# Eight softmax buffers used in place, a lag of three slots, and other homes for four small jobs in a cross-attention and feed-forward kernel

## The chip, the cores and the metric

The kernel runs on one core of one Trainium2 chip. The time is that of the device, from the first to the last instruction of the launch and what the launch adds around it, in microseconds (us). Lower is better. All arithmetic is float32; products that need the precision are made of three fp32r products (low x high, high x low, high x high).

## The reference

Two batches of 2048 tokens of width 512, cross-attention to 128 context tokens with 16 heads of 32, then a feed-forward layer. Both take a layer normalisation without gain or bias, and both add to x:

```
x = x + xattn(layernorm(x), ctx, mask)   # q = x Wq' + bq ; k, v from ctx ; softmax(q k'/sqrt(32) masked) v Wo' + bo
x = x + ffn(layernorm(x))                # relu(x W1 + b1) W2 + b2, inner width 2048
```

## The kernel before, in words

The 4096 tokens are cut into eight blocks of 512 tokens (four tiles of 128). Phase one is attention, block after block, with the result x2 written to DRAM. Phase two is the feed-forward, again block after block, with all weights resident. Each engine has a program of its own, written out by hand and tied to the others by semaphores; an engine does its instructions strictly in their order.

**A block of attention** is 16 slots. Unit u = 4c+j is head j of head group c for all four tiles. In slot 4c TensorE computes the scores of all four units of group c into four PSUM banks (L506). VectorE adds the mask and finds the row maximum, from PSUM to the tile `sc` (function `copy`, L856). ScalarE takes the exponential from `sc` to `pr` (`exps`, L692). VectorE inverts the row sum (`invert`, L845) and GpSimd multiplies (`scale`, L955). TensorE transposes `pr` (`turn`, L517), ScalarE copies the result from PSUM to `pT` (`pT_out`, L684), and once the four units of a group are there, TensorE multiplies them with v (`p_v`, L527). That product is split into a high part by ScalarE (`oT_out`, L706) and a low part by VectorE (`oT_low`, L785). `LAG = 2` says that `turn` of slot u handles unit u-2. `sc`, `pr`, `row_sum` and the like have four buffers; so `exps` of unit u waits until unit u-4 is transposed, and `copy` of unit u until unit u-4 has had its exponential.

**Filling work.** Between these steps TensorE does the projections, in steps of three matmuls of 512 columns: `STEPS` says which parts of which job stand in which slot ("q": the q projection of a head group; "o": the output projection of a tile of the block before; "q0": the first q of the next block). A job's result leaves one of two PSUM banks by VectorE (`q_out` L774, `x2_sum` L779). The next block's x is normalised by VectorE (`normalise`, L762, slots `APPLY_SLOTS`), transposed by TensorE in `X_SLOTS` (`x_turn`, L485), and split into high and low by ScalarE (`x_hi`, L672) and VectorE (`x_lo`, L768).

**Queues that matter here.** The results of `turn`, `p_v` and `x_turn` share two PSUM banks in turn (`RING`): each waits until the result before the last has been taken out. VectorE does in slot u: `copy` of the units named in `COPIES`, the statistics of x (slots 0 to 3), `invert` of unit u-1, then `late` (what slot u-1 left in PSUM: `oT_low`, `x_lo`, `q_out`, `x2_sum`), then `normalise`. ScalarE does `exps(u)`, `oT_out`, `pT_out`, `x_hi`. GpSimd does `scale` of unit u-1, then in some slots the bias of the output (`add_bias`, L942), the mask bias of the next block (`make_bias`, L948, slot 15), the split of a weight (`WO_SLOTS` in the first block; feed-forward weights, `make_weights` L965 and L969, in slots 2 to 15 of the last block), and 1/sqrt of the variances in slot 4.

**Start.** x is normalised and transposed, k is projected for groups 0 and 1, Wq is split (ScalarE and VectorE take two of its four parts, GpSimd two, after its mask bias), and the first q job runs. k of groups 2 and 3 is made in slot 0 and v in slot 1 of the first block.

**The feed-forward weights** come through three staging buffers (`load_chunk`, issued by SyncE), a chunk of w1 and w2 at a time, and GpSimd splits each in four parts. SyncE issues chunks 0 to 2 at the head of the last block and chunks 3 and 4 behind the store of output tile 2 in that block; the DMA of a later tile stands behind them in the same queue.

## Time and profile before

| | us |
|---|---|
| median of 3 runs | 1148.54 (1148.02 to 1149.47) |
| the profiled execution | 1150.99 |
| its span, first to last instruction | 1149.2 |
| busy: TensorE matmul | 1082.6 (94%) |
| busy: VectorE, ScalarE, GpSimd | 502.2, 409.4, 332.7 |
| DMA | 67.10 MB, mean 58 GB/s |

A busy time is the time in which at least one instruction of the engine ran. A matmul's end is modelled, so the busy time of TensorE holds the tail of a matmul that nothing follows. "Idle" beside a row is the time in which the engine did nothing just before it, with the engine and the line that ended it.

### The profile page before, as it was taken

How to read it: one execution, taken by the hardware profiler on the slowest of the kernel's cores; microseconds unless marked ns; L12 is line 12 of the kernel's file. 1: busy time of each engine (PE TensorE's matmuls, PEld its weight loads, DVE VectorE, ACT ScalarE, POOL GpSimd, SP SyncE). 2: the span in 40 equal slices, each digit the busy share in tenths (PEclk: the TensorE clock that was granted, in tenths of full speed). 3: DMA queues.
4: the chain of work that ended last, by engine and by line, in shares of the span. 5: the costliest groups of instructions: out<-in, count | busy, mean ns of one | idle time of the engine just before them, and what ended most of it. 6: DMA issues, size and time to landing. Idle time of an engine off the chain costs nothing.

```text
span 1149.2 us, 18308 instructions
## 1 busy us (share of the span) xinstructions
PE 1082.6 (94%) x5988; PEld 855.1 (74%) x5988; DVE 502.2 (44%) x1800; ACT 409.4 (36%) x1379; POOL 332.7 (29%) x316
## 2 busy tenths in 40 slices
PE   7978989889889879999999999999999999999998
PEld 6556666666666548888888888888888888888887
DVE  3657676676676623434224224224324224323222
ACT  1578787887878740111111111111111111111110
POOL 2356455464554877921001001001001000100100
PEclk8989999999999979999999999999999999999999
DMA  9011221222212337203003003003003003001001
GB/s 320 1 47 38 84 84 54 82 61 83 84 56 84 102 92 217 77 1 110 1 1 110 0 0 110 0 0 110 0 0 110 0 0 108 2 0 49 25 1 37
DMA packets 46192, 67.10 MB, mean 58 GB/s; under 512 B 4272, under 2 KB 17072, under 8 KB 46128
## 3 DMA queue, kind: packets, MB, share of 16 engines
q1 hardware_dynamic: 45696, 66.34, 17.6%
q8 instruction: 27, 0.44, 0.2%
q14 instruction: 37, 0.30, 0.1%
q10 hardware_dynamic: 432, 0.01, 0.0%
HBM read 49.56 MB, written 16.78 MB: 58 GB/s over the span
## 4 chain that ended last, share of the span: by engine, by line
PE 73%; issue 10%; POOL 9%; DVE 4%; DMA 2%; ACT 1%; SPq 0%; POOLq 0%; DVEq 0%
PE bank L457 22%; PE bank L459 22%; PE bank L458 22%; POOL pr L955 6%; DVE sc L856 2%; PE bank L485 2%; PE bank L506 2%; PE bank L517 2%; POOL res L942 1%; PE bank L527 1%; DMA wq_raw<-in_wqT 1%; DMA w_stage<-in_w 1%; POOL mask_bias L948 1%; PE bank L535 1%; POOL rstd L938 0%
## 5 line engine op out<-in xcount | busy, mean ns | idle before, releaser
L736 ACT ACTIVATE h_raw<-bank,b_col 128x512 f32<-128x512 f32 x128 | 88.2, 690 | 592.8 <-PE bank L459 592.8
L886 DVE CAST h_hi<-h_raw 128x512 fp32r<-128x512 f32 x128 | 63.5, 496 | 459.5 <-ACT h_raw L736 459.5
L692 ACT ACTIVATE pr<-sc,neg_max 128x128 f32<-128x128 f32 x512 | 198.4, 391 | 66.8 <-DVE neg_max L856 66.8
L457 PE MATMUL bank<-w_chunk,h_lo 128*128 128x512 f32 x512 | 200.6, 392 | 0.0
L457 PE MATMUL bank<-xT_hi,w_chunk 128*128 128x512 f32 x512 | 200.1, 391 | 0.0
L459 PE MATMUL bank<-xT_hi,w_chunk 128*128 128x512 f32 x512 | 199.8, 390 | 0.0
L458 PE MATMUL bank<-xT_lo,w_chunk 128*128 128x512 f32 x512 | 199.8, 390 | 0.0
L459 PE MATMUL bank<-w_chunk,h_hi 128*128 128x512 f32 x512 | 199.4, 390 | 0.0
L458 PE MATMUL bank<-w_chunk,h_hi 128*128 128x512 f32 x512 | 199.3, 389 | 0.0
L955 POOL TENSOR_TENSOR pr<-pr,row_inv 128x512 f32<-128x512 f32 x128 | 134.6, 1052 | 176.4 <-DVE row_inv L845 176.4
L942 POOL TENSOR_TENSOR res<-res,b_row 128x512 f32<-128x512 f32 x32 | 45.4, 1451 | 411.5 <-DMA res<-x_between 411.5
L856 DVE CUSTOM_DVE_ANT_0 sc<-bank,mask_bias 128x128 f32<-128x128 f32 x512 | 115.5, 285 | 71.0 <-PE bank L506 68.9
L517 PEld LDWEIGHTS bank<-ident,pr 128*128 128x128 f32 x512 | 60.7, 144 | 72.0 <-issue 32.2
L458 PEld LDWEIGHTS bank<-xT_lo,w_chunk 128*128 128x128 f32 x512 | 96.6, 189 | 20.0
L457 PEld LDWEIGHTS bank<-xT_hi,w_chunk 128*128 128x128 f32 x512 | 96.6, 189 | 20.0
L459 PEld LDWEIGHTS bank<-xT_hi,w_chunk 128*128 128x128 f32 x512 | 96.4, 188 | 20.0
L459 PEld LDWEIGHTS bank<-w_chunk,h_hi 128*128 128x128 f32 x512 | 96.1, 188 | 20.1
L458 PEld LDWEIGHTS bank<-w_chunk,h_hi 128*128 128x128 f32 x512 | 96.2, 188 | 19.5
L457 PEld LDWEIGHTS bank<-w_chunk,h_lo 128*128 128x128 f32 x512 | 96.2, 188 | 19.5
L517 PE MATMUL bank<-ident,pr 128*128 128x128 f32 x512 | 82.6, 285 | 23.0 <-POOL pr L955 14.7
L890 DVE TENSOR_TENSOR h_lo<-h_raw,h_hi 128x512 fp32r<-128x512 f32 x128 | 99.4, 776 | 3.4
L692 ACT ACTIVATION_READ_ACCUMULATOR pr<-sc,neg_max 128x1 f32 x512 | 97.4, 190 | 0.0
(60 smaller groups left out, 1275.9 us busy)
## 6 DMA issues: line engine op xcount, KB each, us to landing
xn<-in_x SPq DMA_DIRECT2D x32, 256.0 KB, 2.6
res<-in_x SPq DMA_DIRECT2D x32, 256.0 KB, 2.7
x_between<-res SPq DMA_DIRECT2D x32, 256.0 KB, 2.5
xn<-x_between SPq DMA_DIRECT2D x32, 256.0 KB, 2.6
w_stage<-in_w SPq DMA_DIRECT2D x32, 256.0 KB, 3.8
res<-x_between SPq DMA_DIRECT2D x32, 256.0 KB, 3.0
out<-res SPq DMA_DIRECT2D x32, 256.0 KB, 2.2
mask_sb<-in_mask SPq DMA_DIRECT2D x8, 256.0 KB, 3.0
```

Of the source, the lines that this page charges most:

```text
L457: pe.matmul(out_ap, a_lo, b_hi, start=start, stop=False)
L458: pe.matmul(out_ap, a_hi, b_lo, start=False, stop=False)
L459: return pe.matmul(out_ap, a_hi, b_hi, start=False, stop=stop)
L485: last = pe.transpose(dst[:, w], xn[:, t, w], ident[:, :])
L517: last = pe.transpose(dst[:, t * P:(t + 1) * P], pr[:, u % 4, t, :], ident[:, :])
L692: last = act.activation(pr[:, j, t, :], sc[:, j, t, :], ACT.Exp, bias=neg_max[:, j, t:t + 1], scale=-1.0, accum_out=row_sum[:, j, t:t + 1])
L736: act.activation(h_raw[:, m % 2, :], UP_BANK[m % 2][:, :], ACT.Relu, bias=b1_col[:, m:m + 1]).then_inc(relued, 1)
L856: last = dve.tensor_tensor_reduce(sc[:, j, t, :], S_BANK[j][:, t * KEYS:(t + 1) * KEYS], mask_bias[:, blk.b, t, :], -1.0, 3.4e38, ALU.add, ...
L886: dve.tensor_copy(h_hi[:, m % 2, :], h_raw[:, m % 2, :]).then_inc(hi_done, 1)
L890: dve.tensor_tensor(h_lo[:, m % 2, :], h_raw[:, m % 2, :], h_hi[:, m % 2, :].bitcast(F32), ALU.subtract).then_inc(h_ready, 1)
L942: pool.tensor_tensor(res[:, t, :], res[:, t, :], row[:], ALU.add).then_inc(biased, 1)
L955: pool.tensor_tensor(pr[:, j], pr[:, j], row_inv[:, j, :].unsqueeze(2).to_broadcast([P, 4, KEYS]), ALU.mult).then_inc(scaled, 1)
```

## The change

- `pr` is gone: `exps` and `scale` work in place on `sc`, which now has eight buffers (`DEPTH`), as have `neg_max`, `row_sum` and `row_inv`. `exps` no longer waits for a transpose, `invert` no longer for a scale; the read of scores (`copy`, now `read_scores`) waits until unit u-8 is transposed.
- `LAG` is 3: `turn` in slot u handles unit u-3. `p_v` moves one slot later, to the last slot of a group of four (3, 7, 11, 15), and `STEPS`, `X_SLOTS`, `APPLY_SLOTS` and `BIAS_SLOTS` are laid out anew.
- VectorE does `late(u-1)` first in slot u, ahead of the score reads.
- The high part of a transposed x in attention is made by VectorE (`x_both`), not by ScalarE.
- `normalise` in attention is done by GpSimd; in the feed-forward it stays with VectorE. `make_bias` moves from slot 15 to slot 13.
- At the start, ScalarE and VectorE split three of the four parts of Wq and GpSimd one, ahead of its mask bias; k of group 2 is made ahead of the first q job.
- The first feed-forward weights: SyncE issues chunks 0 to 4 in the block before the last, GpSimd splits eight parts in its slots 6 to 13 and six parts in slots 10 to 15 of the last block (before: 14 parts in slots 2 to 15 of the last block).

```diff
-LAG = 2
+LAG = 3
+DEPTH = 8
 STEPS = {
-    0: [("q", 1, 0, 1)], 1: [("q", 1, 1, 4)], 2: [("q", 2, 0, 2)], 3: [("q", 2, 2, 4), ("o", 0, 0, 1)],
-    4: [("o", 0, 1, 2)], 5: [("o", 0, 2, 4), ("q", 3, 0, 1)], 6: [("q", 3, 1, 2)], 7: [("q", 3, 2, 4)],
-    8: [("o", 1, 0, 1)], 9: [("o", 1, 1, 3)], 10: [("o", 1, 3, 4), ("o", 2, 0, 1)], 11: [("o", 2, 1, 3)],
-    12: [("o", 2, 3, 4)], 13: [("q0", 0, 0, 3)], 14: [("q0", 0, 3, 4), ("o", 3, 0, 1)], 15: [("o", 3, 1, 4)],
+    0: [("q", 1, 0, 1)], 1: [("q", 1, 1, 4)], 2: [("q", 2, 0, 3)], 3: [("q", 2, 3, 4)],
+    4: [("o", 0, 0, 1)], 5: [("o", 0, 1, 4)], 6: [("q", 3, 0, 2)], 7: [("q", 3, 2, 3)],
+    8: [("q", 3, 3, 4)], 9: [("o", 1, 0, 2)], 10: [("o", 1, 2, 4)], 11: [("o", 2, 0, 2)],
+    12: [("o", 2, 2, 4)], 13: [("q0", 0, 0, 3)], 14: [("q0", 0, 3, 4), ("o", 3, 0, 2)], 15: [("o", 3, 2, 4)],
 }
-X_SLOTS = {7: 0, 8: 1, 9: 2, 11: 3}
+X_SLOTS = {6: 0, 8: 1, 9: 2, 10: 3}
-PV_SLOTS = {2: 3, 6: 0, 10: 1, 14: 2}
+PV_SLOTS = {3: 3, 7: 0, 11: 1, 15: 2}
-APPLY_SLOTS = {5: 0, 6: 1, 7: 2, 9: 3}
-BIAS_SLOTS = {1: 0, 3: 1, 6: 2, 9: 3}
+APPLY_SLOTS = {5: 0, 7: 1, 8: 2, 9: 3}
+BIAS_SLOTS = {2: 0, 5: 1, 8: 2, 11: 3}
-W_SLOTS = {u: u - 2 for u in range(2, UNITS)}
+EARLY_W = {6 + n: n for n in range(4 * FREE_CHUNKS)}
+LATE_W = {10 + n: 4 * FREE_CHUNKS + n for n in range(6)}
...
-                if blk.last:
+                if blk.before_last():
...
             def exps(blk, u):
-                j = u % 4
+                n = u % DEPTH
                 act.wait_ge(maxed, blk.at(UNITS, u + 1))
-                wait(act, turned, blk.at(UNITS, u - 3))
                 for t in range(TILES):
-                    last = act.activation(pr[:, j, t, :], sc[:, j, t, :], ACT.Exp, bias=neg_max[:, j, t:t + 1],
-                                          scale=-1.0, accum_out=row_sum[:, j, t:t + 1])
+                    last = act.activation(sc[:, n, t, :], sc[:, n, t, :], ACT.Exp, bias=neg_max[:, n, t:t + 1],
+                                          scale=-1.0, accum_out=row_sum[:, n, t:t + 1])
...
+            def x_both(no, src, t, par):
+                dve.wait_ge(x_done, no + 1)
+                dve.tensor_copy(xT_hi[par][:, :, t * P:(t + 1) * P],
+                                src[:, :].rearrange("p (k j) -> p k j", j=P)).then_inc(x_hi_done, 1)
+                x_lo(no, src, t, par)
...
             def attention(blk):
                 for u in range(UNITS):
                     c, j = divmod(u, 4)
-                    for ahead in COPIES[j]:
-                        copy(blk, 4 * c + ahead)
+                    if not (blk.first and u == 0):
+                        late(*blk.unit(u - 1))
+                    for ahead in READS[j]:
+                        read_scores(blk, 4 * c + ahead)
...
+            def normalise(t, ready):
+
+                pool.wait_ge(rstd_ready, ready)
+                pool.sem_inc(seen, 1)
+                pool.tensor_scalar(xn[:, t, :], xn[:, t, :], mean_var[:, t, 0:1], rstd[:, t:t + 1],
+                                   ALU.subtract, ALU.mult).then_inc(normed, 1)
...
             rstds(1)
+            pool.wait_ge(in_wq, 16)
+            split(wq_raw[:, KC - 1, :], wq_hi[:, KC - 1, :], wq_lo[:, KC - 1, :], wq_split, 0)
             make_bias(blocks_first[0])
...
-                    if u == UNITS - 1 and not blk.last:
+                    if u == UNITS - 3 and not blk.last:
```

## Rows read from the trace of the kernel before

**Rows 1.** The page's busy times, and its row for the score reads (busy, mean ns).
```profile
PE 1082.6 (94%) x5988; PEld 855.1 (74%) x5988; DVE 502.2 (44%) x1800; ACT 409.4 (36%) x1379; POOL 332.7 (29%) x316
...
L856 DVE CUSTOM_DVE_ANT_0 sc<-bank,mask_bias 128x128 f32<-128x128 f32 x512 | 115.5, 285 | 71.0 <-PE bank L506 68.9
```

**Rows 2.** Windows: stretch, length, busy of PE PEld DVE ACT POOL, granted clock, DMA.
```profile
0.00:27.55 27.55, 19.14 (x96) 16.47 (x97) 10.99 (x21) 4.50 (x7) 7.83 (x15) 0.88 0.96 333
27.55:81.76 54.21, 45.02 (x304) 29.56 (x305) 31.44 (x170) 35.04 (x146) 25.12 (x26) 0.87 0.08 26
81.76:365.54 283.78, 252.91 (x2016) 180.84 (x2016) 193.62 (x1031) 227.10 (x916) 151.92 (x139) 1.00 0.22 71
365.54:419.19 53.65, 38.83 (x314) 26.39 (x313) 32.49 (x172) 38.50 (x153) 34.88 (x36) 0.91 0.35 109
430.00:1149.20 719.20, 715.93 (x3215) 593.73 (x3213) 232.95 (x405) 101.64 (x155) 102.34 (x92) 1.00 0.13 43
```

**Rows 3.** TensorE in order of time in one middle block: start, length, instruction [idle before].
```profile
176.15 1.17 PE L506 MATMUL bank<-kT,qT 32*128 32x128 f32 x32
...
181.39 0.63 PE L517 MATMUL bank<-ident,pr 128*128 128x128 f32 x4 [0.65 <-POOL pr L955]
...
194.62 1.07 PE L527 MATMUL bank<-pT,v_sb 128*32 128x512 f32 x8 [0.60 <-ACT pT L684]
...
203.14 0.65 PE L485 MATMUL bank<-ident,xn 128*128 128x128 f32 x4 [1.58 <-DVE xT_lo L768]
...
215.30 0.49 PE L457 MATMUL bank<-xT_hi,wq_lo 128*128 128x512 f32 x1 [1.58 <-DVE xT_lo L768]
...
216.10 0.40 PE L457 MATMUL bank<-xT_hi,wq_lo 128*128 128x512 f32 x1
...
216.79 0.39 PE L457 MATMUL bank<-xT_hi,wq_lo 128*128 128x512 f32 x1
```

**Rows 4.** ScalarE in order of time in the same block.
```profile
178.63 0.40 ACT L692 ACTIVATE pr<-sc,neg_max 128x128 f32<-128x128 f32 x1 [1.77 <-DVE neg_max L856]
...
180.66 0.39 ACT L692 ACTIVATE pr<-sc,neg_max 128x128 f32<-128x128 f32 x1
...
193.90 0.58 ACT L684 ACTIVATE pT<-bank 128x512 f32<-128x512 f32 x1
```

**Rows 5.** Groups of instructions over the whole span: busy us, mean ns, idle before.
```profile
L768 DVE TENSOR_TENSOR xT_lo<-bank,xT_hi 128x512 fp32r<-128x512 f32 x64 | 41.9, 676 | 11.5 <-ACT xT_hi L672 11.4
L948 POOL TENSOR_SCALAR mask_bias<-mask_sb 128x512 f32<-128x512 int32 x8 | 15.7, 1961 | 6.0 <-DMA mask_sb<-in_mask 5.9
```

**Rows 6.** Single lines: x count: duration ns min/median/max, first and last start us.
```profile
L762 DVE TENSOR_SCALAR xn<-xn,mean_var,rstd x64: 514/546/1415, 9.2 to 1048.1; 128x512 f32<-128x512 f32 x64
...
L965 POOL TENSOR_SCALAR w_chunk<-w_stage x32: 611/622/1063, 378.8 to 485.2; 128x512 fp32r<-128x512 f32 x32
```

**Rows 7.** The chain that ended last, 412 to 420 us: start, length, what.
```profile
412.80 4.54 DMA w_stage<-in_w
...
418.04 1.01 POOL pr L955
...
419.19 0.87 PE bank L517 x3
```

**Rows 8.** The start, in order of time: GpSimd, VectorE, TensorE (the last row: first block's group 1).
```profile
14.96 2.13 POOL L948 TENSOR_SCALAR mask_bias<-mask_sb 128x512 f32<-128x512 int32 x1 [5.89 <-DMA mask_sb<-in_mask]
...
14.59 1.71 DVE L807 TENSOR_TENSOR wq_lo<-wq_raw,wq_hi 128x512 fp32r<-128x512 f32 x2 [0.53 <-ACT wq_hi L712]
...
21.15 0.77 PE L457 MATMUL bank<-xT_hi,wq_lo 128*128 128x512 f32 x1 [5.89 <-issue]
...
22.57 0.63 PE L457 MATMUL bank<-xT_hi,wq_lo 128*128 128x512 f32 x1
...
23.85 0.63 PE L457 MATMUL bank<-xT_hi,wq_lo 128*128 128x512 f32 x1
...
45.59 1.17 PE L506 MATMUL bank<-kT,qT 32*128 32x128 f32 x32
```

More of the change, by code:

```diff
@@ L140, in bank, with before_last @@
         return next(x[3] for x in self.jobs() if x[:2] == (kind, which))
+    def before_last(self):
+        return isinstance(self.i, int) and (self.i, self.b) == (PAIRS - 1, 0)
     def x_no(self, t):
@@ L201, in build @@
         rstd = sb("rstd", [P, TILES])
-        neg_max = sb("neg_max", [P, TILES, 4])
-        row_sum = sb("row_sum", [P, TILES, 4])
-        row_inv = sb("row_inv", [P, TILES, 4])
+        neg_max = sb("neg_max", [P, DEPTH, 4])
+        row_sum = sb("row_sum", [P, DEPTH, 4])
+        row_inv = sb("row_inv", [P, DEPTH, 4])
         xn = sb("xn", [P, TILES, D])
@@ L406, in attention @@
                     for t in range(1, TILES):
-                        if blk.last and t == TILES - 1:
+                        if blk.before_last() and t == TILES - 1:
                             for m in range(STAGE, EARLY):
@@ L516, in turn @@
                 for t in range(TILES):
-                    last = pe.transpose(dst[:, t * P:(t + 1) * P], pr[:, u % 4, t, :], ident[:, :])
+                    last = pe.transpose(dst[:, t * P:(t + 1) * P], sc[:, u % DEPTH, t, :], ident[:, :])
                 last.then_inc(turned, 1)
@@ L557, in _ @@
             k_product(1)
-            pe.wait_ge(wq_ready, KC // 2)
-            pe.wait_ge(wq_split, KC)
             pe.wait_ge(x_out, TILES)
+            k_product(2)
+            pe.wait_ge(wq_ready, KC - 1)
+            pe.wait_ge(wq_split, 2)
             job_steps(0, JOB_BANK[0], "q0", 0, 0, KC)
@@ L651, in _ @@
             up(0, 1)
+            turn(end, 2)
             p_v(end, GROUPS - 1, late_by=1)
@@ L710, in _ @@
             act.wait_ge(in_wq, 16)
-            for k in range(KC // 2):
+            for k in range(KC - 1):
                 act.activation(wq_hi[:, k, :], wq_raw[:, k, :], ACT.Copy).then_inc(wq_hi_done, 1)
@@ L804, in _ @@
             k_out(0)
-            for k in range(KC // 2):
+            for k in range(KC - 1):
                 dve.wait_ge(wq_hi_done, k + 1)
@@ L809, in _ @@
             k_out(1)
+            k_out(2)
             q_out(0, JOB_BANK[0], 0, 0)
@@ L841, in invert, with read_scores @@
             def invert(blk, u):
-                t = u % TILES
+                n = u % DEPTH
                 dve.wait_ge(exped, blk.at(UNITS, u + 1))
-                wait(dve, scaled, blk.at(UNITS, u - 3))
-                dve.reciprocal(row_inv[:, t, :], row_sum[:, t, :]).then_inc(inverted, 1)
-            def copy(blk, u):
+                dve.reciprocal(row_inv[:, n, :], row_sum[:, n, :]).then_inc(inverted, 1)
+            def read_scores(blk, u):
                 c, j = divmod(u, 4)
                 dve.wait_ge(scored, blk.at(UNITS, 4 * c + 4))
-                wait(dve, exped, blk.at(UNITS, u - 3))
+                wait(dve, turned, blk.at(UNITS, u + 1 - DEPTH))
                 if u == 0:
@@ L871, in attention @@
                         mean(blk.at(TILES, TILES + STATS_SLOTS[u]), STATS_SLOTS[u])
-                    if not (blk.first and u == 0):
-                        late(*blk.unit(u - 1))
-                    if u in APPLY_SLOTS:
-                        normalise(APPLY_SLOTS[u], blk.at(1, 2))
             all_pairs(dve, attention)
@@ L979, in _ @@
             rstds(1)
+            pool.wait_ge(in_wq, 16)
+            split(wq_raw[:, KC - 1, :], wq_hi[:, KC - 1, :], wq_lo[:, KC - 1, :], wq_split, 0)
             make_bias(blocks_first[0])
-            pool.wait_ge(in_wq, 16)
-            for k in range(KC // 2, KC):
-                split(wq_raw[:, k, :], wq_hi[:, k, :], wq_lo[:, k, :], wq_split, 2 * (k - KC // 2))
-            pool.wait_ge(wq_split, KC)
             def attention(blk):
@@ L1000, in attention @@
                                                ALU.add).then_inc(wo_step, 1)
-                    if u == UNITS - 1 and not blk.last:
+                    if u == UNITS - 3 and not blk.last:
                         make_bias(Block(blk.i + blk.b, 1 - blk.b))
-                    if blk.last and u in W_SLOTS:
-                        if W_SLOTS[u] == 4 * FREE_CHUNKS:
+                    if blk.before_last() and u in EARLY_W:
+                        make_weights(EARLY_W[u], EARLY_W[u] + 1)
+                    if blk.last and u in LATE_W:
+                        if u == min(LATE_W):
                             pool.wait_ge(job_done, blk.job("q", GROUPS - 1) + 1)
-                        make_weights(W_SLOTS[u], W_SLOTS[u] + 1)
+                        make_weights(LATE_W[u], LATE_W[u] + 1)
                     if u == RSTD_SLOT:
                         rstds(blk.at(1, 2))
+                    if u in APPLY_SLOTS:
+                        normalise(APPLY_SLOTS[u], blk.at(1, 2))
                     if u == min(BIAS_SLOTS) and blk.b == 1 and blk.prev().first:
@@ L1017, in _ @@
             scale(*Block(PAIRS, 0).unit(-1))
-            made_parts = len(W_SLOTS)
+            made_parts = len(EARLY_W) + len(LATE_W)
             for t in range(TILES - 1):
```

24 lines of the change are left out of this document (9 added, 15 removed).

## The prediction, made before the changed kernel was run

> **What bounds the kernel now.** I read the page's busy times first: TensorE is busy 94% of the span, no other engine half of it [rows 1]. That is an average over two phases, so next the windows, cut where a block's first scores start [rows 2]. After 430 us the feed-forward keeps TensorE busy 715.93 of 719.20 us at full clock: nothing the change does can shorten it. The six middle attention blocks take 283.78 us, 47.30 each, with TensorE idle 30.87 us, 5.15 each. The start (27.55 us), the first block (54.21) and the last (53.65) each hold more idle time or a lower granted clock (0.87 to 0.91). What can be won lies in these four pieces.
>
> In a middle block the reader should look at TensorE's bracketed waits [rows 3]: for GpSimd's scaled weights in slot 1 (0.65 us), for `pT` ahead of `p_v` (0.60), and twice 1.58 us for a low part of x. Three smaller ones make up the 5.15. Each wait also hides the modelled tail of the matmul before it, about 0.2 us, so that the dense work of a block is near 47.30 - 5.15 - 7 x 0.2 = 40.8 us.
>
> **Middle blocks.** The two waits of 1.58 us have one cause: the x result of slots 8 and 11 leaves PSUM by VectorE, which at that time stands at the score reads of the next group, two units of some 0.9 us (115.5 us for 128 units [rows 1]), themselves waiting for TensorE's scores. The change puts `late` ahead of the reads and moves the last x to slot 10, away from a group's border. Both waits go. The wait for scaled weights in slot 1 goes because LAG 3 gives unit 15 one more slot.
>
> What is late next? ScalarE. It starts a group's first exponential 178.63 - 176.15 = 2.48 us after the scores start [rows 3, 4], and takes 180.66 - 178.63 = 2.03 us per unit, `pT_out` included [rows 4]. Its `pT_out` of a group's third slot therefore starts at 2.48 + 3 x 2.03 - 0.48 = 8.1 us after the scores (0.48 being what `pT_out` adds to a unit), `p_v` follows 194.62 - 193.90 = 0.72 later [rows 3, 4], at 8.8; it takes 1.0 and the transpose behind it 0.5, both estimated from their lengths. So no group can be shorter than 10.3 us: a floor that the change creates by putting `p_v` in the last slot of every group. TensorE's own work per group, with a step of three matmuls at 0.69 to 0.80 us (216.10 to 216.79, 215.30 to 216.10 [rows 3]), scores 1.1 (the row's 1.17 less its tail), is by slots of the new `STEPS`: group 0, 8 steps, 9.6; group 1, 7 steps and one x, 9.3; group 2, 8 steps and three x, 10.5; group 3, 10 steps, 11.0; together 40.4, which agrees with 40.8.
> - Group 0: 10.35 (0.7 lost to the floor).
> - Group 1: 10.5. The floor, and 0.15 because VectorE now has `oT_low` and `q_out` (0.7 each, like L768's 0.676 [rows 5]) ahead of the reads: `oT_low` can start only when ScalarE is through with unit 3.
> - Group 2: 11.3. Each x now costs VectorE two passes in a row, some 1.35 us; no row shows a plain copy from PSUM on VectorE, so I bound it by its other full-tile instructions: 0.51 (L762's shortest, from SBUF [rows 6]) to 0.7, and take 0.65, nearest to L768, which reads the same bank [rows 5]. Slots 8, 9 and 10 hold an x each, and the third waits for the second to leave: about 0.8 us.
> - Group 3: 11.1, on TensorE's own work.
>
> Sum 43.25; taking the dense work as 40.8 instead of 40.4 gives 43.6, and I take 43.5. Gain 47.3 - 43.5 = 3.8 a block. By load nobody objects: ScalarE falls from 37.9 us a block to 35.9 (227.10 / 6, less four x), VectorE stays near 32.3 (193.62 / 6), having lost four normalisations and gained four copies, and GpSimd rises from 25.3 (151.92 / 6) to 28.
>
> **GpSimd's normalisation** decides whether x2 and x3 are there in time. No row shows GpSimd with two per-partition operands. Its nearest rows are the one-input two-operation form of the same tile, median 0.622 us [rows 6], and the mask bias, the same form from int32 with a comparison, 1.96 us [rows 5]. I take 0.65 for its nearness in type and operations and keep 1.96 for the range. VectorE paid 0.514 to 1.415 us for the same work, 0.546 in the median [rows 6].
>
> The spread from 0.514 to 1.415 us of one and the same instruction fits what the Trainium skill says in SBUF — State Buffer (Who interferes with whom): a one-input VectorE instruction in its fast form takes the port pair that GpSimd shares, and the second comer blocks. By that rule the move removes a collision of the two engines; the sum counts nothing for it. The Trainium skill's GPSIMD Engine Reference (introduction, and 4.1 Engine selection) speaks against the move: ordinary elementwise work is roughly twice as slow there, one-input forms excepted. By the plain factor of two the normalisation would be 1.0 us, some 0.7 us a block more and the kernel 1111; the row of 0.622 sides with the exception.
>
> **Block before the last.** Eight weight parts (0.62 high; the low ones double that) now stand in GpSimd's slots 6 to 13, ahead of three normalisations. I charge 1 us. Six middle blocks: 6 x 3.8 - 1 = 21.8 us. (SyncE issues five chunks there; their waits on GpSimd end in slot 13, before tile 3 is stored after slot 15, so nobody waits behind them.)
>
> **Start.** TensorE's first q job waits until 21.15 us for GpSimd, which makes the mask bias first, from 14.96 [rows 8]. Now GpSimd has one part: Wq has landed by 14.0, since VectorE's first low part, at 14.59, already has ScalarE's high part behind it [rows 8], and a high and a low part end near 15.9. VectorE has three: 14.59 + 1.71 for two, 0.9 for the third, 17.2. The job starts near 17.3, 3.9 earlier. Before, it began after 5.89 us without a matmul and three matmuls took 1.28 us (22.57 to 23.85), the 1.2 GHz level, where a middle block's take 0.69, the 2.4 GHz level [rows 3, 8]. Now k of group 2 fills the gap, and 12 matmuls save 4 x 0.59 = 2.4. Scores start near 21.3 instead of 27.55: gain 6.3. If the clock fell all the same, 3.9.
>
> **First block** (54.21): k of group 2 has left it, 1.8. Its groups 1 to 3 take 81.76 - 45.59 = 36.2 us [rows 2, 8]; they have no output projection and sit on the floor of 10.3 or on the x chain, 10.3 + 11.3 + 11.1 = 32.7, a gain of 3.5; 0.6 is given back by `WO_SLOTS` beside the normalisation. Gain 4.7.
>
> **Last block** (53.65). The chain shows why it is longer than the others: the DMA of chunk 3 (4.54 us) was issued behind the store of tile 2, GpSimd waited for it in a weight split, and the `scale` queued behind it held TensorE's transpose until 419.19 [rows 7]. The chunk now comes a block earlier. By the group times above, with the last transpose behind `oT_low`, 10.3 + 10.5 + 11.3 + 11.9, and 0.3 for the dense work: 44.3. Gain 9.3, and 0.5 for the first matmuls behind it, which ran at a lower clock. 9.8.
>
> **Sum.** 6.3 + 4.7 + 21.8 + 9.8 = 42.6 us. The profiled span 1149.2 becomes 1106.6; the median of the runs stands 0.7 below that span, 1148.54, and becomes 1105.9.
>
> **Rivals.**
> - *GpSimd's normalisation costs 1.96.* x2 is then 1.3 us late in slot 9 and x3, behind the output bias and a `scale`, 3.1 in all: 3.3 a block with x0, times eight, 26 us: 1132. For it: the only row with such a price is of the same instruction form. Against: its int32 input. 0.12.
> - *The waits only change place.* The new floor under `p_v`, the x chain and `late` cost what the old waits did, and middle blocks stay at 47.3. What is left is the start 6.3, k 1.8, and the last block down to the others, 6.4: 1134. For it: ScalarE is 36 of 43.5 us busy and every group hangs on its third transpose. 0.08.
> - *Dense.* ScalarE and VectorE keep up with everything, blocks at 40.8: another 2.7 x 8 = 21 us, 1085. Against: the arithmetic of 10.3. 0.08.
> - *Slower: VectorE's new order locks the engines in step.* At each group's border VectorE now stands at `oT_low`, which waits for ScalarE behind unit 3's exponential, and the next reads, and with them the next exponentials, stand behind it. I charge 0.15 us. It begins to cost when `oT_low` and its followers end more than 1.4 us after the scores, and decides when a border costs 1.4 us beyond my sum (42.6 over 31 borders). If ScalarE runs a whole unit late, 2.03 us, that is 31 x 2.03 = 63: 1169. Against: ScalarE waits 1.77 us at each border now [rows 4], which is its cover. 0.05.
> - *It does nothing that can be measured*, gains and losses cancelling: 0.02.
>
> **How the numbers follow.** My forecast has 0.65 and its own range is 1094 to 1118. The range for 8 in 10 leaves out the dense case and the slower ones, and takes in the price of 1.96: 1094 to 1134. Faster by over 0.2% (which is about what a measurement of this kernel can tell from no change): 0.65 + 0.12 + 0.08 + 0.08 = 0.93; within 0.2%: 0.02; slower: 0.05.
>
> **What would show it.** In the profile after: middle blocks of 43 to 44 us; no wait for L768 of 1.58 at slot 12 or 13, but short ones in slots 9 and 10 and one ahead of `p_v` in groups 0 and 1; the `p_v` to `pT` distance ruling those groups at 10.3; the GpSimd normalisation at 0.6 to 0.7; first scores near 21.3; no DMA in the chain near the end of attention. I am wrong if groups 0 and 1 take 9.5 or 11.5, if the normalisation is over a microsecond, or if VectorE's reads start more than 1.8 us after the scores.

## The result, and the profile after

The changed kernel takes 1155.82 us (median of 5 runs, 1153.37 to 1159.4) against 1148.54 (5 runs, 1146.97 to 1149.47) before: 1.0064 times as long, 95% interval 1.0041 to 1.0087. I had forecast 1105.9 with a range of 1094 to 1134 and gave "slower" a chance of 0.05. The profiled execution took 1153.92 us, its span is 1152.1.

The windows of the kernel after, cut where a block's first scores start, the last one up to the first matmul of the feed-forward (columns as in [rows 2]):
```profile
0.00:21.49 21.49, 18.18 (x105) 16.01 (x105) 13.04 (x23) 5.02 (x8) 6.59 (x13) 1.00 0.94 328
21.49:77.16 55.67, 41.71 (x293) 27.34 (x293) 29.95 (x168) 32.83 (x143) 32.98 (x30) 0.85 0.19 63
77.16:126.71 49.55, 44.79 (x338) 31.98 (x337) 31.39 (x171) 35.61 (x149) 33.73 (x29) 0.93 0.18 54
174.70:222.57 47.87, 41.92 (x337) 30.27 (x336) 32.09 (x172) 35.49 (x149) 32.69 (x27) 1.00 0.23 73
222.57:273.58 51.01, 43.50 (x337) 31.49 (x337) 32.26 (x172) 35.73 (x149) 32.68 (x27) 0.97 0.21 68
321.47:373.74 52.27, 43.11 (x338) 31.49 (x337) 32.20 (x172) 35.73 (x149) 39.74 (x35) 0.97 0.35 110
373.74:423.13 49.39, 38.36 (x318) 26.74 (x317) 32.17 (x173) 36.12 (x150) 37.88 (x35) 0.97 0.22 72
```
The start is what I had forecast, 21.49 us against 27.55 [rows 2]. Everything after it is longer than forecast: the undisturbed middle block 47.87 instead of 43.5 (before 47.30), three others 49.6, 51.0 and 52.3, the first 55.67 instead of 49.5. GpSimd is busy 32.7 us in a middle block where I had put 28.

Groups of instructions of the kernel after, over the whole span (busy us, mean ns | idle time before, who ended it):
```profile
L948 POOL TENSOR_SCALAR xn<-xn,mean_var,rstd 128x512 f32<-128x512 f32 x32 | 66.5, 2077 | 0.0
L489 PE MATMUL bank<-ident,xn 128*128 128x128 f32 x256 | 39.0, 287 | 47.1 <-POOL xn L948 46.5 <-DVE xn L763 0.3
L768 DVE CAST xT_hi<-bank 128x512 fp32r<-128x512 f32 x32 | 21.9, 686 | 54.6 <-PE bank L489 54.6
```
The first row is the whole surprise: GpSimd's normalisation takes 2.077 us, where I had put 0.65 and VectorE needed 0.546 [rows 6]. TensorE stands 46.5 us in front of `x_turn` for it, and VectorE 54.6 us at the head of `late`, at the copy `x_both` that takes the transposed x out of PSUM.

How the price becomes a delay is seen in one stretch of a middle block of the kernel after, groups 1 and 2: first GpSimd in order of time, then VectorE, then TensorE (start, length, instruction [idle before]):
```profile
191.96 2.08 POOL L948 TENSOR_SCALAR xn<-xn,mean_var,rstd 128x512 f32<-128x512 f32 x1
...
200.41 1.04 POOL L966 TENSOR_TENSOR sc<-sc,row_inv 128x512 f32<-128x512 f32 x1 [0.94 <-DVE row_inv L851]
201.44 2.07 POOL L948 TENSOR_SCALAR xn<-xn,mean_var,rstd 128x512 f32<-128x512 f32 x1
203.47 1.28 POOL L953 TENSOR_TENSOR res<-res,bo_row 128x512 f32<-128x512 f32 x1
204.71 1.04 POOL L966 TENSOR_TENSOR sc<-sc,row_inv 128x512 f32<-128x512 f32 x1
205.74 2.07 POOL L948 TENSOR_SCALAR xn<-xn,mean_var,rstd 128x512 f32<-128x512 f32 x1
...
197.14 0.69 DVE L792 TENSOR_TENSOR oT_lo<-bank,oT_hi 128x512 fp32r<-128x512 f32 x1 [0.84 <-ACT oT_hi L710]
...
200.15 0.17 DVE L851 RECIPROCAL row_inv<-row_sum 128x4 f32<-128x4 f32 x1
...
194.10 0.66 PE L489 MATMUL bank<-ident,xn 128*128 128x128 f32 x4 [2.12 <-POOL xn L948]
...
196.96 1.17 PE L510 MATMUL bank<-kT,qT 32*128 32x128 f32 x32
...
203.56 0.65 PE L489 MATMUL bank<-ident,xn 128*128 128x128 f32 x4 [1.22 <-POOL xn L948]
...
207.87 0.66 PE L489 MATMUL bank<-ident,xn 128*128 128x128 f32 x4 [1.83 <-POOL xn L948]
```
GpSimd ends the normalisation of x0 at 194.04, and TensorE has stood for it for 2.12 us. In group 2, GpSimd can start only when the row sum of the group before is inverted: that inversion stands in VectorE's order behind `oT_low` and two score reads and comes at 200.15. From 200.41 to 207.81 GpSimd then works without a gap: a `scale`, x2, the output bias, a `scale`, x3. TensorE, which transposes each x one slot after GpSimd makes it, waits 1.22 us for x2 and 1.83 us for x3. Between 190.94 and 208.82 GpSimd is idle for 0.94 us in all. So its queue is full in these slots, although it is busy for only 32.7 of the block's 47.87 us.

VectorE's long standing at `x_both` looks like a cause, because the next inversion stands behind it. In this block it holds no normalisation back: when GpSimd comes to the `scale` behind a late `x_turn`, it comes straight from work of its own. Only behind x3, the block's last, does it idle for such an inversion (1.92 us), and group 3 is 11.15 us long here as in the kernel of experiment 2, which has no dear normalisation.

### The profile page after: what moved, and what is told of

The parts are those of the page before. It is cut to its first block, busy times and chain, and to the rows that moved or that the text cites. A ratio compares the mean times of both kernels' runs of the same rounds, so it can differ in the third digit from the quotient of the medians.

```text
span 1152.1 us, 18089 instructions
## 1 busy us (share of the span) xinstructions
PE 1080.4 (94%) x5988; PEld 856.4 (74%) x5988; DVE 501.0 (43%) x1801; ACT 392.4 (34%) x1348; POOL 392.3 (34%) x346
## 4 chain that ended last, share of the span: by engine, by line
PE 69%; POOL 15%; issue 9%; ACT 3%; DVE 2%; DMA 0%; POOLq 0%; SPq 0%; DVEq 0%
PE bank L461 21%; PE bank L462 21%; PE bank L463 21%; POOL sc L966 6%; POOL xn L948 5%; ACT sc L696 2%; POOL res L953 2%; PE bank L489 1%; PE bank L531 1%; DVE sc L862 1%; PE bank L510 1%; POOL rstd L942 1%; PE bank L521 1%; ACT pT L689 1%; PE bank L539 1%
## 5 line engine op out<-in xcount | busy, mean ns | idle before, releaser
L696 ACT ACTIVATE sc<-sc,neg_max 128x128 f32<-128x128 f32 x512 | 198.4, 391 | 75.9 <-DVE neg_max L862 74.6
L966 POOL TENSOR_TENSOR sc<-sc,row_inv 128x512 f32<-128x512 f32 x128 | 132.9, 1041 | 128.7 <-DVE row_inv L851 128.1
L461 PEld LDWEIGHTS bank<-xT_hi,w_chunk 128*128 128x128 f32 x512 | 96.1, 188 | 19.9
L521 PEld LDWEIGHTS bank<-ident,sc 128*128 128x128 f32 x512 | 61.9, 144 | 49.2 <-issue 15.1
L696 ACT ACTIVATION_READ_ACCUMULATOR sc<-sc,neg_max 128x1 f32 x512 | 97.4, 190 | 0.0
L521 PE MATMUL bank<-ident,sc 128*128 128x128 f32 x512 | 81.4, 283 | 4.7 <-ACT pT L689 3.9
```

Of the source, the lines that this page charges most:

```text
L461: pe.matmul(out_ap, a_lo, b_hi, start=start, stop=False)
L521: last = pe.transpose(dst[:, t * P:(t + 1) * P], sc[:, u % DEPTH, t, :], ident[:, :])
L696: last = act.activation(sc[:, n, t, :], sc[:, n, t, :], ACT.Exp, bias=neg_max[:, n, t:t + 1], scale=-1.0, accum_out=row_sum[:, n, t:t + 1])
L966: pool.tensor_tensor(sc[:, n], sc[:, n], row_inv[:, n, :].unsqueeze(2).to_broadcast([P, 4, KEYS]), ALU.mult).then_inc(scaled, 1)
```

## The experiments

"After" in the edits is the changed kernel, "before" the old one. Edits that recur are shown once.

**1. The normalisation back on VectorE**, the rest of the change as it is. It stands last in VectorE's slot.
```diff
 # VectorE's attention
+                    if u in APPLY_SLOTS:
+                        normalise(APPLY_SLOTS[u], blk.at(1, 2))
...
 # GpSimd's attention
-                    if u in APPLY_SLOTS:
-                        normalise(APPLY_SLOTS[u], blk.at(1, 2))
```


> The changed kernel with one part undone: in attention the normalisation of x is VectorE's again (after the slot's other work), nothing else. Theory A (the price of GpSimd's normalisation, 2.08 us where I had taken 0.65, and what queues behind it, made the loss): the waits for it (46.5 us before x_turn over the span) go, middle blocks fall from 47.9 to 43.5-44, and the kernel comes near my forecast, 1104 to 1112 us. Rival B (the new order itself, with p_v in a group's last slot and late ahead of the reads, costs as much as the old waits): middle blocks stay at 46 or more, 1135 to 1150 us.

Measured 1117.49 us (1116.0 to 1121.59), ratio to before 0.9734 [0.9708, 0.976]. So GpSimd's normalisation costs the changed kernel 1155.8 - 1117.5 = 38.3 us, and all the rest of the change is worth 31, where I had forecast 42.6 for the whole. The kernel is 5 us slower than the 1104 to 1112 expected of it; its undisturbed middle block takes 44.36 us (161.46 to 205.82), just above the 43.5 to 44.

**2. The normalisation on GpSimd with constants in place of the two per-partition operands**, and with `mult, add` in place of `subtract, mult`. x is then not normalised in attention, apart from the first block, so the output isn't the reference's.
```diff
-                pool.tensor_scalar(xn[:, t, :], xn[:, t, :], mean_var[:, t, 0:1], rstd[:, t:t + 1],
-                                   ALU.subtract, ALU.mult).then_inc(normed, 1)
+                pool.tensor_scalar(xn[:, t, :], xn[:, t, :], 1.0, 0.0,
+                                   ALU.mult, ALU.add).then_inc(normed, 1)
```


> The changed kernel, but GpSimd's normalisation multiplies by the constant 1 and adds 0 in place of the two per-partition operands, so x is not normalised in attention after the first block: same tile, same queue place, two operations, other kind of operand. It measures the price by itself. If the per-partition operands make the 2.08 us, this takes 0.62 and, by theory A, the kernel is within 5 us of the run with the normalisation on VectorE (1104 to 1114). If the place in GpSimd's queue is at fault whatever the price, it stays above 1130.

Measured 1116.05 us, 0.972 [0.9704, 0.9736]. Two of its groups and five of its windows:
```profile
L948 POOL TENSOR_SCALAR xn<-xn 128x512 f32<-128x512 f32 x32 | 19.8, 618 | 0.7
L489 PE MATMUL bank<-ident,xn 128*128 128x128 f32 x256 | 37.5, 281 | 15.2 <-POOL xn L948 14.9 <-DVE xn L763 0.3
```
```profile
21.20:71.14 49.94, 39.55 (x293) 26.16 (x293) 30.07 (x169) 32.85 (x143) 27.59 (x30) 0.92 0.21 71
71.14:115.76 44.62, 42.59 (x337) 31.25 (x336) 31.12 (x171) 35.11 (x148) 27.50 (x28) 0.97 0.20 60
...
159.50:203.13 43.63, 41.49 (x338) 30.31 (x337) 31.94 (x172) 35.21 (x149) 26.92 (x27) 1.00 0.27 80
203.13:249.88 46.75, 42.92 (x338) 30.77 (x337) 32.13 (x172) 35.56 (x149) 26.90 (x27) 0.96 0.24 74
...
293.52:339.18 45.66, 41.64 (x338) 30.27 (x337) 32.17 (x172) 35.32 (x149) 33.88 (x35) 1.00 0.40 124
```
This has the price that I had predicted: the instruction with the same shape and type takes 0.618 us in this form, and the middle block is then 43.63 us (forecast 43.5), the first 49.94 (49.5). So the 38 us lie in the price of the instruction and not in its place in the queue alone. What in the form makes the price is open: the edit changes the operands and the operations together. Every GpSimd `tensor_scalar` of some 0.62 us in these kernels has the constants 1 and 0 with `mult, add` (the weight splits too), and the mask bias takes 1.96 us with two constants, but with a comparison and an int32 input [rows 5]. No run has `subtract, mult` with constants.

The surplus of the kernel after can now be added up. Here is the same stretch of the middle block in a2, TensorE, then GpSimd:
```profile
177.54 0.66 PE L489 MATMUL bank<-ident,xn 128*128 128x128 f32 x4 [0.76 <-POOL xn L948]
...
180.40 1.17 PE L510 MATMUL bank<-kT,qT 32*128 32x128 f32 x32
...
183.85 1.04 POOL L966 TENSOR_TENSOR sc<-sc,row_inv 128x512 f32<-128x512 f32 x1 [2.42 <-DVE row_inv L851]
184.86 0.62 POOL L948 TENSOR_SCALAR xn<-xn 128x512 f32<-128x512 f32 x1
185.44 1.28 POOL L953 TENSOR_TENSOR res<-res,bo_row 128x512 f32<-128x512 f32 x1
186.74 1.04 POOL L966 TENSOR_TENSOR sc<-sc,row_inv 128x512 f32<-128x512 f32 x1
187.75 0.62 POOL L948 TENSOR_SCALAR xn<-xn 128x512 f32<-128x512 f32 x1
```
In both kernels the `scale` ahead of x2 starts 3.45 us after the group's scores. From there to the end of x3 it is 7.40 us in the kernel after and 4.52 in a2: 2.88 more, two normalisations at 1.46 each. Group 2 is 14.46 us long against 11.58, which is 2.88 more. The wait for x0 is 2.12 against 0.76, and group 1 is 11.84 against 10.47, 1.37 more. x1 costs nothing, as GpSimd's idle time behind it falls from 2.42 to 0.94 us. Together 4.25 us, and the block is 47.87 against 43.63. Three of the four surpluses come through to TensorE, nearly in full, and nothing in this block multiplies them.

**3. One part of the change alone in the old kernel**: the normalisation on GpSimd, or the early weights.
```diff
 # first kernel: as edit 1, the other way round, slots 5, 6, 7, 9 as before
...
 # second kernel
-W_SLOTS = {u: u - 2 for u in range(2, UNITS)}
+EARLY_W = {6 + n: n for n in range(4 * FREE_CHUNKS)}
+LATE_W = {10 + n: 4 * FREE_CHUNKS + n for n in range(6)}
...
-                if blk.last:
+                if blk.before_last():
```


> The kernel before with one part of the change alone: the normalisation in attention on GpSimd, in the same slots 5, 6, 7 and 9. Theory A: 2.08 us each there too; x_turn in slots 7 to 9 and the scales queued behind it become late, 1.5 to 3 us a block, so 1160 to 1172 us. If the old schedule has enough slack to hide it (x is turned two slots after its normalisation), within 2 us of 1148.5.

> The kernel before with the feed-forward weights' new places alone (chunks 0 to 4 issued in the block before the last, eight parts in its slots 6 to 13, six in slots 10 to 15 of the last). The DMA wait of 4.6 us before the last transpose goes, and GpSimd's load in the last block falls by eight parts: last block from 53.65 to 47-48 us, block before it up by 0-1: 1141 to 1143.5 us. If GpSimd's extra work in the block before costs what the last block gains, 1147 to 1149.

The normalisation alone: 1158.45 us, 1.0081 [1.0064, 1.0098], 9.9 us slower (expected 1160 to 1172). The weights alone: 1139.2, 0.9915 [0.9898, 0.9931], 9.3 us faster, a little more than expected. In the first, the normalisation takes the same 2.079 us, but x is in time; what TensorE waits for is the `scale` queued behind it:
```profile
L517 PE MATMUL bank<-ident,pr 128*128 128x128 f32 x512 | 82.7, 285 | 38.8 <-POOL pr L960 33.8 <-DVE oT_lo L785 2.4 <-ACT pT L684 2.2
L485 PE MATMUL bank<-ident,xn 128*128 128x128 f32 x256 | 37.2, 280 | 3.0 <-DVE xT_lo L768 2.9
```
So the same price costs 9.9 us in the old order and 38.3 in the new one. The undisturbed middle block (178.23 to 225.91) is 47.68 us long, only 0.35 more than before. Why the new order is so much more sensitive is the next question.

**4. Inversion first, normalisation earlier.** I took the loss for a circle over three engines (a late normalisation makes `x_turn` late, `late` waits for it with the inversion behind it, the `scale` and the next normalisation wait for that). Two edits to the changed kernel, alone and together: the inversion of a row sum ahead of `late` and of the score reads on VectorE, and the normalisation one to two slots earlier on GpSimd. And the counter-test: the old kernel with the normalisation on GpSimd and its distance to `x_turn` cut to one slot, as the change has it.
```diff
 # d1 and e1, VectorE's attention
                     if not (blk.first and u == 0):
+                        invert(*blk.unit(u - 1))
                         late(*blk.unit(u - 1))
...
-                    if not (blk.first and u == 0):
-                        invert(*blk.unit(u - 1))
...
 # d2 and e1
-APPLY_SLOTS = {5: 0, 7: 1, 8: 2, 9: 3}
+APPLY_SLOTS = {4: 0, 5: 1, 6: 2, 7: 3}
...
 # e2, the old kernel
-APPLY_SLOTS = {5: 0, 6: 1, 7: 2, 9: 3}
+APPLY_SLOTS = {6: 0, 7: 1, 8: 2, 10: 3}
```


> The changed kernel (GpSimd normalises), VectorE doing the inversion of unit u-1 ahead of late(u-1) and the reads instead of behind them. This cuts theory C's circle without touching the order in which PSUM is freed: scale, and with it the next normalisation, no longer stand behind VectorE's wait for x_turn. Theory C: the waits of TensorE for GpSimd's normalisation (46.5 us) fall by a third or more, 1135 to 1146 us. Rival D (GpSimd's own queue of 1.04 + 2.08 + 1.28 us in a slot is the whole of it): 1152 to 1158.

> The changed kernel with GpSimd's normalisations in slots 4 to 7 instead of 5, 7, 8 and 9, so that each x is normalised two or three slots ahead of its transpose (6, 8, 9, 10), as in the kernel before, where the same 2.08 us cost only 9.8 us in all. If the distance decides, the waits for the normalisation nearly go and the kernel is at 1120 to 1132 us. If GpSimd's load decides (slots 4 to 7 then hold 15 us of its work beside 10.5 us of TensorE's), the scales of units 4 to 7 become late instead and it stays at 1145 to 1160.

> The changed kernel, GpSimd normalising in slots 4 to 7, and VectorE's inversion ahead of late. If the wait at the head of late and the short distance are two parts of one circle (x_turn waits for GpSimd, the inversion behind that wait, the scale, the next normalisation), either cut opens it and the two together give little more than the better one: 1124 to 1130 us. If they are two separate losses, they add up: 1117 to 1120.

> The kernel before with GpSimd normalising, each x one slot ahead of its transpose (slots 6, 7, 8, 10 for transposes in 7, 8, 9, 11) instead of one to two. If distance makes the loss, x_turn waits for GpSimd here as well and it is 5 to 20 us slower than the 1158.5 of slots 5, 6, 7, 9. If the old schedule is safe for another reason (its late stands behind the inversion, so no circle can close), it stays within 4 us of 1158.5.

| kernel | median us | ratio to before | GpSimd's normalisation costs | one undisturbed middle block | TensorE waits for it |
|---|---|---|---|---|---|
| after (one slot ahead, `invert` behind `late` and the reads) | 1155.82 | 1.0064 | 38.3 | 47.87 | 46.5 |
| d1: `invert` first | 1135.96 | 0.9885 [0.9867, 0.9903] | 18.5 | 45.48 | 25.9 |
| d2: normalisation earlier | 1128.89 | 0.9825 [0.9809, 0.9842] | 11.4 | 45.27 | 12.7 |
| e1: both | 1118.89 | 0.9743 [0.9718, 0.9768] | 1.4 | 44.25 | none |
| b1: old order | 1158.45 | 1.0081 | 9.9 | 47.68 | none |
| e2: old order, one slot | 1160.07 | 1.0102 [1.0081, 1.0123] | 11.5 | 47.27 | 9.1 |

The cost is the median less that of a1 (the first four rows) or of before; 1.4 is within the noise. The last column is the waits of `x_turn` in the whole span. The windows of the middle block in d1, d2 and e1:
```profile
165.32:210.80 45.48, 41.87 (x337) 30.27 (x336) 32.74 (x171) 35.44 (x149) 32.24 (x27) 1.00 0.25 76
```
```profile
162.31:207.58 45.27, 41.70 (x338) 30.18 (x337) 32.17 (x172) 35.61 (x149) 32.60 (x27) 1.00 0.26 77
```
```profile
163.61:207.86 44.25, 41.75 (x338) 30.32 (x337) 32.60 (x171) 35.43 (x149) 32.21 (x27) 1.00 0.25 79
```
The instruction takes 2.08 us in all three. With both edits nothing that can be told from noise is left of its price: 32 instructions of 2.08 us, hidden. But e1 came out where I had expected two separate losses (1117 to 1120), and not where one circle would have put it (1124 to 1130). The edits save 19.9 and 26.9 us alone and 36.9 together; they cannot save more than the 38.3 there are. The rows say what each does. In d1 the inversions at the groups' borders no longer stand behind `oT_low` and two reads, so GpSimd starts its row of work earlier: the `scale` ahead of x2 comes 2.37 us after the scores instead of 3.45, and groups 1 and 2 are 1.33 and 1.08 us shorter. In d2 each x is made two or three slots ahead of its transpose, so the waits for it shrink, and TensorE waits for the `scale` instead, 13.3 us in all. Of the 18.5 us that d1 leaves, 8.1 are in the block before the last, where the eight weight parts stand in GpSimd's queue too: 52.34 us against 44.24 in a1.

In the old order the shorter distance costs 1.6 us more, and the intervals of e2 and b1 overlap. So distance alone does not make the loss. What protects the old order is not shown: it also has longer groups, and its last two normalisations stand two slots apart.

**5. What is `late` first worth?** It is the part that I had credited with two waits of 1.58 us a block. With the normalisation on VectorE (c2) and on GpSimd (c3), `late` goes back behind the score reads and `invert`.
```diff
-                    if not (blk.first and u == 0):
-                        late(*blk.unit(u - 1))
                     for ahead in READS[j]:
                         read_scores(blk, 4 * c + ahead)
...
+                    if not (blk.first and u == 0):
+                        late(*blk.unit(u - 1))
```


> The kernel with the normalisation back on VectorE, and late(u-1) last in a slot again. It prices the new order without GpSimd's normalisation. If late first is worth what I forecast of it (it ended the two waits of 1.58 us a block), this is 1.5 to 3 us a block slower than 1117.5, 1130 to 1142. If the moved x_turn and the lag did that by themselves, 1115 to 1121.

> The changed kernel (GpSimd normalises), but VectorE does late(u-1) last in a slot again, behind the score reads and the inversion. Theory C (the 2.08 us are multiplied by a circle: x_turn waits for GpSimd, VectorE stands at the head of late waiting for that x_turn, the inversion behind it starts late, so the scale and the next normalisation on GpSimd start late): with late last, the inversions no longer wait for x_turn, the waits of slots 9 and 10 shrink, and the kernel gains 10 to 25 us, 1131 to 1146. Rival D (the late x is simply GpSimd's own queue: scale, normalisation and bias in a row): within 5 us of 1155.8, or slower, because x and oT leave PSUM later.

Measured 1193.46 us, 1.0389 [1.0368, 1.041], and 1195.7, 1.0419 [1.0397, 1.044]. The order is worth 76 us beside a1, where I had expected 13 to 25, and c3, which I had expected to be 10 to 25 us faster than the kernel after, is 40 slower. The row of TensorE's transposes in c2, and two of them in order of time:
```profile
L521 PE MATMUL bank<-ident,sc 128*128 128x128 f32 x512 | 88.1, 300 | 64.4 <-DVE oT_lo L792 62.9 <-ACT pT L689 1.5
```
```profile
214.37 1.17 PE L510 MATMUL bank<-kT,qT 32*128 32x128 f32 x32
218.45 0.65 PE L521 MATMUL bank<-ident,sc 128*128 128x128 f32 x4 [2.01 <-DVE oT_lo L792]
```
With `p_v` in a group's last slot, its result shares its bank with a transpose of the next group's first slots; if `oT_low` stands behind the two score reads, TensorE waits some 2 us at a border. The new layout depends on `late` first: without it, the kernel is 1193.5 - 1148.5 = 45 us slower than before. And with blocks that long, GpSimd's normalisation costs 2.2 us (c3 less c2, hardly clear of noise), not 38. That the longer slots hide it is my reading; in c3 `invert` is also ahead of `late` again.

**6. Smaller parts, beside a1.** The high part of x back on ScalarE (c1); ScalarE's exponentials last in its slot (d3); the middle loop written out (c4).
```diff
 # c1: ScalarE's attention; VectorE calls x_lo for x_both
+                    if u in X_SLOTS:
+                        t = X_SLOTS[u]
+                        x_hi(blk.x_no(t), RING_BANK[RING.index(("x", t)) % 2], t, 1 - blk.b)
...
 # d3: ScalarE's attention
                 for u in range(UNITS):
-                    exps(blk, u)
...
                         pT_out(blk, u)
+                    exps(blk, u)
...
 # c4
-            with eng.Fori(1, PAIRS - 1) as i:
+            for i in range(1, PAIRS - 1):
```


> The kernel with the normalisation back on VectorE, and the high part of x back on ScalarE too. ScalarE is what bounds groups 0 and 1 in my forecast (10.35 and 10.5 us), each high part adds 0.5 us behind the exponential of its slot, and x leaves PSUM only after it. I expect group 1 up by 0.5 us (x0 in slot 6, ahead of p_v), group 2 unchanged or up by 0.5: 1119 to 1126. Rival: VectorE, with two passes over each x, was the late one in group 2 (12.2 us measured, 11.3 forecast), and the kernel gets 3 to 6 us faster.

> The kernel with the normalisation back on VectorE; ScalarE takes p_v's and the transpose's results out of PSUM ahead of the slot's exponentials, not behind them. It tests the floor of my forecast (a group cannot be shorter than 10.3 us because pT_out of its third slot stands behind three units of exponentials). If the floor is what holds groups 0 and 1 at 10.4 and 10.6 us, they fall to 9.6 to 10.0 and the kernel gains 6 to 12 us, 1105 to 1111. Rival: ScalarE then waits for TensorE's transposes in every slot, the exponentials become late and the next group's weights with them: 1125 us or more.

> The kernel with the normalisation back on VectorE, and the hardware loop over the middle pairs written out. Its block 4, the first of the loop's second pass, took 47.8 us where its neighbours took 44.4, behind an idle time of 1.28 us on ScalarE that nothing in the trace explains. If the jump back costs it (code fetched anew), the idle time goes, block 4 takes 44.4, and the kernel is 3 us faster than 1117.5. If it is no matter of the loop, the same.

Measured 1116.42 us, 0.9729 [0.9705, 0.9753]; 1116.62, 0.9712 [0.9696, 0.9728]; 1117.52, 0.973 [0.9714, 0.9747]. None can be told from a1. I had expected c1 at 1119 to 1126, d3 at 1105 to 1111, and c4 3 us under a1 if the gap told of below went, which it did. In d3 TensorE's wait for `pT` ahead of `p_v` falls from 15.8 us to about 5, but its wait at `x_turn` for the x before rises from 7.3 to 13.2. The first row is a1's, the other two are d3's:
```profile
L489 PE MATMUL bank<-ident,xn 128*128 128x128 f32 x256 | 37.0, 278 | 12.4 <-DVE xT_lo L775 7.3 <-DVE xn L763 5.1
```
```profile
L489 PE MATMUL bank<-ident,xn 128*128 128x128 f32 x256 | 37.8, 282 | 18.4 <-DVE xT_lo L775 13.2 <-DVE xn L763 5.2
L531 PE MATMUL bank<-pT,v_sb 128*32 128x512 f32 x256 | 36.7, 646 | 5.7 <-ACT pT L689 5.2
```
Its middle block (160.38 to 204.26 us) is 43.88 us long against a1's 44.36, as group 0 falls from 10.37 to 9.90 us: ScalarE's order does set the floor of that group. The gain does not reach the median: in the profiled executions d3 begins the feed-forward 2.8 us earlier than a1 (385.13 against 387.91) and ends 1.1 earlier.

**7. Putting parts together.** d4: a1 with the high part on ScalarE, `invert` first and APPLY_SLOTS {5: 0, 6: 1, 7: 2, 8: 3}. e3: a1 with these slots, `invert` first and the exponentials last.

> Normalisation back on VectorE and one slot earlier where it can be (slots 5, 6, 7, 8), the high part of x on ScalarE, inversion ahead of late. TensorE still waited 5 us for the normalisation and 5 us for the low parts in the run with the high part on ScalarE (1116.4). I expect 3 to 6 us less, 1110 to 1114. If the waits only move behind pT_out, 1115 to 1118.

> Normalisation on VectorE in slots 5, 6, 7, 8, inversion ahead of late, ScalarE's exponentials behind its PSUM reads. The floor under p_v was gone with the last of these in group 0 (9.9 instead of 10.4 us) but the transposes of x then waited 13 us for VectorE's low parts. With the inversion first these do not get shorter, with the earlier normalisation the 5 us of waits for it go: 1109 to 1114 us. If VectorE's two passes over x are the bound, 1115 to 1118.

d4: 1114.79 us (1113.44 to 1117.93), 0.9706 [0.9683, 0.9729], the best of all, though its interval overlaps that of a1. e3: 1164.83, 1.0141 [1.012, 1.0162], 47 us worse than a1 where I had expected 1109 to 1114. Its exponentials last cost nothing in d3, its other two edits nothing in d4, where the high part was ScalarE's. Its waits, in sum, times, and the longest:
```profile
PE bank L521 <- DVE oT_lo L792: 23.3, 27, 3.0
PE bank L489 <- DVE xT_lo L775: 17.5, 16, 2.4
...
PE bank L521 <- DVE xT_lo L775: 16.1, 15, 2.1
```
With `invert` first and the exponentials last, everything that VectorE takes out of PSUM stands behind an inversion, that behind an exponential, that behind ScalarE's reads of PSUM, and these behind TensorE. That this chain makes the loss is my reading of the program and these waits; no run tests it.

## Why the prediction was wrong, step by step

- **The step that failed** is "I take 0.65 for its nearness in type and operations". I weighed the two neighbours by type and operation: 0.622 for a float input [rows 6], 1.96 for an int32 input with a comparison [rows 5]. What I had noted and not weighed is that neither has a per-partition operand. Experiment 2 changes the operands, and the operations with them, and finds 2.077 against 0.618; which of the two makes the price stays open. The price cost 38.3 us of the 49.9 by which the forecast missed. Behind it, the Trainium skill's GPSIMD Engine Reference (4.1 Engine selection): I took its exception for one-input forms as siding with 0.622. It holds for the form with constants, 0.618; the form with two operands per partition took 3.8 times VectorE's 0.546.
- **The rival that held that price was itself too cheap.** I gave 1.96 us a chance of 0.12 and 3.3 us a block, 26 in all, 1132. Its way of adding up GpSimd's queue was right: 3.1 for x2 and x3, measured 2.88. The term that it had too small is x0, which it gave 0.2 and which costs 1.37, because GpSimd, held until VectorE has inverted the row sum at the group's border, reaches x0 with no time to spare. Measured block by block (after less a2, from the windows) it is 5.7 in the first block, 4.9, 4.2 and 4.3 in the next three shown, 6.6 where the eight weight parts stand beside it, 4.2 in the last. What makes GpSimd start late was in the diff: I had named what `late` first frees, and not that `invert`, and through it GpSimd, now stands behind `late` and the reads. Putting it in front gives 19.9 us back.
- **The slower rival** asked for the wrong victim. It had `oT_low` at a group's border hold up the exponentials. `oT_low` and two reads do stand ahead of an inversion there, and GpSimd idles for it, but the reads start 1.5 us after the scores, within my 1.8, and groups 0 and 3 keep their length. Scores start at 174.70, 185.12, 196.96, 211.42 and 222.57 us: groups of 10.42, 11.84, 14.46 and 11.15, against 10.35, 10.5, 11.3 and 11.1 forecast. The surplus is in the groups with `x_turn`.
- **The floor under `p_v`** held: groups 0 and 1 of a2 take 10.43 and 10.47 us, as forecast, with the short wait ahead of `p_v` (13.3 us in all in a2), and d3 lowers group 0 by moving the exponentials. Group 2 takes 11.58, forecast 11.3. "Dense" is out.
- **VectorE's copy from PSUM** was put at 0.65 us; it takes 0.69. That it is an advantage over ScalarE's copy is not shown: c1 gives the same time.
- **Start.** Forecast 17.3 for the first q job and 21.3 for the scores, at full clock. TensorE in the kernel after:
```profile
17.49 0.50 PE L461 MATMUL bank<-xT_hi,wq_lo 128*128 128x512 f32 x1 [0.49 <-DVE wq_lo L814]
...
21.49 0.73 PE L510 MATMUL bank<-kT,qT 32*128 32x128 f32 x16 [0.94 <-DVE qT L781]
```
  The gain is 6.1 of 6.3 us.
- **Last block.** In a2 it takes 45.15 us up to the first matmul of the feed-forward, where before took 54.38 (365.54 to 419.92) and my sums give 45.1. The early weights in the old kernel give 9.3 us by themselves.
- **What a2 still lacks.** Even at the forecast price the change gains 32.5 us, not 42.6. The span of a2 is 1113.7, mine was 1106.6. The six middle blocks hold 6.0 of these 7.1: one has 46.75 us (below), the one before the last 45.66 where I charged 44.5, the first of them 44.62 at a granted clock of 0.97. Another 3.0 is my step from span to median: I put the median 0.7 below the span, and that of a2 is 2.4 above it.
- **By load nobody objects** was true over a block and useless: VectorE, ScalarE and GpSimd are all under 36 of 47.87 us in the block after. In the slots that count, GpSimd is idle for 0.94 of 17.9 us.

## What to carry to other kernels

Before a step moves to another engine, look for a row of that engine with the same kinds of operands and the same operations, not only the same shape and type; if there is none, measure that one instruction first, or plan the order so that it holds at the high price. A load per block does not show a queue that is full for six slots: start where the engine is last held by another, add up what stands in its order up to the result that is waited for, and compare that with when it is wanted. Here 1.46 us more on each of four instructions became 4.2 us of a block, three of the four nearly in full, and with the queue started earlier and the results made earlier nothing that can be seen. A step that waits moved to the head of a queue puts everything behind it later, so ask for each of these who needs it. Reorderings that are harmless in two kernels need not be harmless together, and an order freed on one engine (`late` first) may be what another part of the change depends on, so edits are to be priced in pairs as well.

## What the runs showed of the hardware that I had not expected

- GpSimd's `tensor_scalar` on 128 x 512 float32 takes 2.07 to 2.09 us as `subtract, mult` with two per-partition operands and 0.618 as `mult, add` with two constants. VectorE pays 0.54 for the first form.
- VectorE's normalisation beside GpSimd: in c2 one takes 1.26 us, begun at 208.45 while GpSimd's `scale` runs from 208.39 to 209.43, where the usual length is 0.54. It ends 0.28 us after the `scale`.
```profile
208.39 1.04 POOL L968 TENSOR_TENSOR sc<-sc,row_inv 128x512 f32<-128x512 f32 x1
208.45 1.26 DVE L763 TENSOR_SCALAR xn<-xn,mean_var,rstd 128x512 f32<-128x512 f32 x1 [0.26 <-POOL rstd L944]
```
  This agrees with the rule of the Trainium skill, SBUF — State Buffer (Who interferes with whom), that the two share a port pair. Freeing VectorE of it did not pay for the move.
- The kernel after has one gap on ScalarE that no row explains, in the second unit of the block at which the middle loop begins its second pass. a1, a2, c2, c3, d1, d2 and e1, whose program for ScalarE is the same as that of after, have one too, of 1.2 to 1.6 us. In the same block VectorE has such a gap in b1, e2, d1, d3, d4 and e1, of 1.3 to 3.1 us. The kernel before, b2, c1 and e3 have the loop and no such gap, and c4, without the loop, has none either. In the kernel after, ScalarE's gap, then TensorE; and VectorE's in d3:
```profile
227.74 0.40 ACT L696 ACTIVATE sc<-sc,neg_max 128x128 f32<-128x128 f32 x1 [1.28 <-issue]
```
```profile
233.29 1.06 PE L531 MATMUL bank<-pT,v_sb 128*32 128x512 f32 x8 [2.47 <-ACT pT L689]
...
235.21 2.09 PE L510 MATMUL bank<-kT,qT 32*128 32x128 f32 x32
```
```profile
206.82 0.69 DVE L792 TENSOR_TENSOR oT_lo<-bank,oT_hi 128x512 fp32r<-128x512 f32 x1 [3.09 <-issue]
```
  The gap of 1.28 us becomes a wait of 2.47 on TensorE, after which the scores take 2.09 us instead of 1.17, about half speed: the granted clock of this block is 0.97, and it is 51.01 us long, 3.1 more than the block before. With the loop written out (c4) the block is as long as its neighbours, 44.26 us against 44.27 and 44.21, where a1 has 47.80 against 44.36. So, as far as these traces go, the gap goes with the loop's second pass and with the program of the engine that has it; what in these makes it stays open, and the medians of c1 and c4, whose traces are without it, are no lower than a1's.
